# Attention scores and their bias issued two banks at a time instead of four

### What is the reference?

```python
scores = jnp.einsum('bhqd,bhkd->bhqk', q, k)
rel = rel_emb[clip(pos[None, :] - pos[:, None], -32, 32) + 32]
scores = scores + jnp.einsum('bhqd,qkd->bhqk', q, rel)
attn = softmax(where(causal, scores, -1e18), axis=-1)
ctx = jnp.einsum('bhqk,bhkd->bhqd', attn, v) + jnp.einsum('bhqk,qkd->bhqd', attn, rel)
```

### What was edited?

`scores` now takes the four tiles of a part as two groups of two: the scores of two tiles (`two_heads`), then their bias, then the scores and the bias of the other two. The waits on the ring are the same for each tile, but those of the third and fourth tile now stand behind the bias of the first two.

```diff
-                for r in range(first, first + 4):
+                for r in (first, first + 2):
+                    two_heads(i, rnd, k, half, part, r)
+                    if r == 0:
+                        pe.wait_ge(s_bh if rnd == 1 else s_bl, (i + 1) * BG)
+                    for r in (r, r + 1):
+                        add_bias(r, BH[k], rnd == 1, s_r1)
+                        if rnd == 2:
+                            add_bias(r, BL[k], True, s_r2)
+
+            def two_heads(i, rnd, k, half, part, first):
+
+                for r in (first, first + 1):
                     if r >= RING:
                         pe.wait_ge(s_mx if rnd == 1 else s_ex, i * 24 + r - RING + 1)
...
                             mm(dst[:, x * P:(x + 1) * P], KG[k][rows, g, P:S], QG[k][rows, g, P:S],
                                start=(x == 0), stop=False, skip_group_check=True)
-                if first == 0:
-                    pe.wait_ge(s_bh if rnd == 1 else s_bl, (i + 1) * BG)
-                for r in range(first, first + 4):
-                    add_bias(r, BH[k], rnd == 1, s_r1)
-                    if rnd == 2:
-                        add_bias(r, BL[k], True, s_r2)
```

### What does the profiler show before the change?

The page is one execution under the profiler, slowest core; times in us unless marked ns, Lnnn a source line. Parts: engine busy times, 40 slices in busy tenths (PEclk is TensorE's granted clock), DMA queues, the critical chain, the costliest instruction groups (busy, mean ns, idle before and its releaser), DMA issues.

```text
span 899.7 us, 26099 instructions
## 1 busy us (share of the span) xinstructions
PE 829.2 (92%) x10422; PEld 568.0 (63%) x10422; DVE 580.5 (65%) x1609; ACT 374.6 (42%) x727; POOL 267.0 (30%) x265
## 2 busy tenths in 40 slices
PE   4789899999988979999999999989989899999996
PEld 3576456666645635555555565545566689999886
DVE  8587776666778987677786877876554523333315
ACT  3573122222257215536254362646745334444430
POOL 2580000000376401021110211204677334555440
PEclk9787999999979856978979789798999999999999
DMA  7700333247006851141342413313231447777838
GB/s 202 300 5 0 102 105 103 103 134 248 12 1 189 275 171 57 28 109 28 101 87 62 108 31 99 72 32 73 61 94 48 153 140 226 219 226 225 221 111 269
DMA packets 107696, 108.68 MB, mean 121 GB/s; under 512 B 48620, under 2 KB 93500, under 8 KB 106652
## 3 DMA queue, kind: packets, MB, share of 16 engines
q1 hardware_dynamic: 103052, 97.92, 38.1%
q0 software_dynamic: 4544, 9.35, 3.0%
HBM read 82.25 MB, written 44.78 MB: 141 GB/s over the span
## 4 chain that ended last, share of the span: by engine, by line
PE 67%; DVE 12%; DMA 7%; issue 4%; ACT 4%; SPq 3%; POOL 3%; POOLq 0%; DVEq 0%; ACTq 0%
PE bank L2003 7%; PE bank L2234 7%; PE bank L2244 7%; PE bank L1837 5%; PE bank L1826 5%; PE bank L1838 5%; PE bank L1894 5%; PE bank L1920 4%; DVE sb_arena L1426 3%; PE bank L1943 3%; PE bank L1975 3%; PE bank L2164 3%; DMA expert_results<-sb_arena 2%; ACT sb_arena L981 2%; PE bank L1925 2%
## 5 line engine op out<-in xcount | busy, mean ns | idle before, releaser
L1426 DVE TRANSPOSE_TENSOR_REDUCE sb_arena<-bank 128x16 f32<-128x512 f32 x192 | 120.3, 685 | 27.1 <-PE bank L1943 26.1
L981 ACT ACTIVATE sb_arena<-bank 128x512 f32<-128x512 f32 x192 | 99.3, 607 | 46.3 <-PE bank L1943 46.3
L1072 ACT ACTIVATE sb_arena<-bank,sb_arena 128x256 f32<-128x256 f32 x156 | 65.2, 470 | 93.5 <-PE bank L2234 92.7
L810 POOL DMA_INDIRECT expert_results<-sb_arena x78 | 74.7, 957 | 92.9 <-DVE sb_arena L1690 80.4
L905 ACT ACTIVATE sb_arena<-bank 128x512 f32<-128x512 f32 x64 | 38.2, 597 | 139.0 <-PE bank L1838 139.0
L1826 PEld LDWEIGHTS bank<-sb_arena 128*128 128x128 f32 x512 | 67.0, 194 | 40.6 <-issue 27.9
L2234 PE MATMUL bank<-sb_arena 128*128 128x256 f32 x312 | 78.4, 396 | 2.0 <-DVE sb_arena L1686 1.8
L1826 PE MATMUL bank<-sb_arena 128*128 128x128 f32 x512 | 69.5, 279 | 9.0 <-DVE sb_arena L1252 9.0
L2244 PE MATMUL bank<-sb_arena 128*128 128x128 f32 x624 | 76.1, 276 | 0.0
L1252 DVE TENSOR_TENSOR sb_arena<-sb_arena,bank 128x512 f32<-128x512 f32 x64 | 43.7, 684 | 46.8 <-ACT sb_arena L905 46.7
L2244 PEld LDWEIGHTS bank<-sb_arena 128*128 128x128 f32 x624 | 73.1, 193 | 0.0
(11 more groups left out here) (261 smaller groups left out, 1396.9 us busy)
## 6 DMA issues: line engine op xcount, KB each, us to landing
sb_arena<-in_w SPq DMA_DIRECT2D x39, 578.0 KB
dispatched_rows<-in_padding SPq DMA_DIRECT2D x8, 2064.0 KB, 9.6
sb_arena<-dispatched_rows SPq DMA_DIRECT2D x39, 129.0 KB, 2.2
sb_arena<-q_parts SPq DMA_DIRECT2D x8, 512.0 KB, 6.0
sb_arena<-k_parts SPq DMA_DIRECT2D x8, 512.0 KB, 7.2
context_rel<-sb_arena SPq DMA_DIRECT2D x256, 8.0 KB
sb_arena<-expert_results SPq DMA_DIRECT2D x16, 256.0 KB, 6.1
q_parts<-sb_arena SPq DMA_DIRECT2D x24, 128.0 KB, 2.9
```

The lines of the kernel that those rows point to most:

```text
L810: nc.gpsimd.indirect_dma_start(yD[:, :], bass.IndirectOffsetOnAxis(ap=rid[:, k, r:r + 1], axis=0), YS[:, k, r, :], None).then_inc(s_yo[k], 16)
L981: nc.scalar.activation(dst, src, ACT.Exp).then_inc(s_ex, 1)
L1426: v.tensor_reduce(dst.rearrange("p h b -> p (h b)"), bank[r % RING][:, :].rearrange("p (b c) -> p b c", c=32), AX, ALU.max, apply_transpos ...
```

### How long did it take before?

| | |
|---|---|
| median of 3 runs (lowest to highest) | 897.82 us (892.47 to 897.89) |
| profiled execution: its own time / span | 901.54 us / 899.7 us |
| mean granted TensorE clock | 0.902 |
| PE busy | 829.2 us (92%) |
| DVE busy | 580.5 us (65%) |
| ACT busy | 374.6 us (42%) |

### What was predicted before the run?

TensorE was taken as busy nearly throughout a middle pair and pacing round 2 after the change; 7 x (+1.5 - 0.4) = +7.7 us, less about 1.5 us in the first pair, net +6: 904 us, range 889 to 917 us.

### What happened to the run time?

Change in run time: +3.0%.

| | before | changed |
|---|---|---|
| median (lowest to highest, runs) | 897.86 us (892.47 to 902.27, 10) | 924.42 us (920.07 to 930.88, 10) |
| ratio | | 1.0297, 95% interval 1.0263 to 1.0331 |
| span of the profiled execution | 899.7 us | 918.5 us |

A forecast was written before the change was run, and what follows sets the result against it.

The forecast's parts named there:

- the filling and emptying between scores and bias: On TensorE: said to be most of the 0.54 us turn over four tiles, hidden only by four row groups together.
- Two turns of two tiles take 0.9 to 1.0 us, 0.4 us more a part: Scores and bias on TensorE: estimated 0.9 to 1.0 us for two turns, against 0.54 us for one over four tiles.
- Round 1 loses 1.2 to 1.8 us a pair: Round 1, middle pairs: last three parts, bound by TensorE, lose 0.4 us each, earlier ones 0 to 0.3 us.
- a thing that might help: Round 2's clock of 0.70: steadier work might lift it, one of the ways named to come out faster.
- Round 2 gains 0.3 to 0.5 us a pair: Round 2: gain of 0.3 to 0.5 us a pair, mainly at the change to the next round, with earlier first maxima.
- the pace of 2.3 to 2.6 us a part: Round 2 after the change: TensorE sets the pace, some 2.3 to 2.6 us a part, against ScalarE's 2.61 us today.
- The first pair's round 1 gains 1.5 us: First pair, round 1: no other work for TensorE; gains about 1.5 us as VectorE runs without gaps.
- The last pair is even: Last pair: predicted to neither gain nor lose time.
- the 7.7 us of the forecast: Seven pairs, each losing 1.5 us in round 1 and gaining 0.4 us in round 2: +7.7 us.

The follow-up runs named there:

- first trace: The profiled execution of the changed kernel, two groups of two tiles in both rounds, against the kernel before: 920.32 us.
- second trace: The changed kernel run once more, unaltered, against the kernel before: median 924.16 us, ratio 1.0346; the traced execution took 926.09 us.

### Why the prediction had the direction and not the size

**The main cause.** The change made each part of the scores take two turns of scores and bias on TensorE in place of one, and a turn costs nearly the same however few tiles it serves: 0.54 us for four tiles, 0.50 us for two, 0.49 us for one, at full clock. There are 96 parts (8 pairs, two rounds, six parts of four tiles), so the second turns are 96 x 0.46 = 44 us more of TensorE's time, and TensorE is the engine that has almost none to spare (it waited 0.7 us of 20.1 in a first round). With one tile at a time the kernel took 1072.6 us; with two in the first part of each round put back to four 914.9 us; with all waits for the ring moved ahead of the turns, so that nothing is handed on earlier and nothing waits for the ring between the two turns, it still took 923.3 us, where the change takes 924.2.

**What half clock adds.** At full clock little of this shows. Where no part of round 1 but the first was at half clock, it took 1.4 us more (22.9 us against about 21.5), and a second round at full clock took 0.6 us less or better (14.68 and 15.23 us against 15.83), since ScalarE had set the pace there: about 0.8 us a pair. The traces of both kernels have stretches at half clock in nearly every pair. Before, they fell on the first part of round 1 and on the later parts of round 2, which ScalarE paced. There half clock cost little: the first part of round 2 took 2.29 us at full clock (pairs 2 to 7) and 2.61 us at half (the first pair). With two turns it takes 2.38 and 3.17 us. The second part of round 1 takes 2.44 us at full clock and 4.24 us at half with two turns, 2.58 and 3.51 us with one (the 3.51 in the kernel that has two turns in round 2 only). So the second turn costs most where the clock is at half, and the more parts TensorE paces, the more of the half clock is paid for.

**Why a turn doesn't shrink.** The four tiles of a part use four different groups of 32 rows, and their matmuls run side by side. In a turn one group still has to pass its own two scores of 256 columns. The scores' share of a turn is 0.32 us at full clock and 0.54 us at half (the bias starts so long after them). Halving the clock thus adds 0.22 us, so about 0.22 us of the 0.32 us follow the clock and the other 0.10 us do not. As an estimate, the 0.22 us are the 512 columns of one group at one column a cycle (512/1.2 - 512/2.4 = 213 ns by the two clock levels). By this estimate most of the scores' share is the work of one group, rather than, as the prediction had it, the filling and emptying between scores and bias. Taking tiles out of a turn leaves groups of rows empty, no more. A change of shape may add to it: between the last weight load of the scores (32x128) and the first of the bias (32x32) the load path stands idle for 0.21 us, while relative scores (32x32 too) follow the bias at once. Weight loads and matmuls of the second round after:

```profile
377.31 0.12 PEld L1931 LDWEIGHTS bank<-sb_arena 32*128 32x128 bf16 x4
...
377.63 0.14 PEld L1948 LDWEIGHTS bank<-sb_arena,sb_identb 32*32 32x32 bf16 x16 [0.21 <-issue]
377.64 0.26 PE L1948 MATMUL bank<-sb_arena,sb_identb 32*32 32x128 bf16 x8
377.69 0.86 PEld L1894 LDWEIGHTS bank<-sb_arena 32*32 32x32 bf16 x32
377.69 0.27 PE L1894 MATMUL bank<-sb_arena 32*32 32x64 bf16 x2
377.70 0.25 PE L1948 MATMUL bank<-sb_arena,sb_identb 32*32 32x128 bf16 x8
...
378.76 0.23 PEld L1936 LDWEIGHTS bank<-sb_arena 32*128 32x128 bf16 x8 [0.21 <-ACT sb_arena L981]
...
379.10 0.14 PEld L1948 LDWEIGHTS bank<-sb_arena,sb_identb 32*32 32x32 bf16 x16
```

The relative scores start at 377.69, with bias matmuls on either side of them. The Trainium skill (TensorEngine Tiling (Array Packing), Key Properties) says that changing the tiling mode, and not just the tile, drains the engine; the trace agrees as far as these rows go: a gap in the loads of 0.21 us, or 0.11 us, where the shape changes, and none where it stays. The 0.11 us is that of a part whose scores are four matmuls of 128 columns a tile: its loads take 0.23 us in place of 0.12, and the bias starts 0.34 us after the scores all the same. So the gap is largely the scores' own time; how much of it is a drain was not separated by an experiment.

**The steps of the prediction, one by one.**

- "Two turns of two tiles take 0.9 to 1.0 us, 0.4 us more a part": right, 1.00 us, 0.46 us more, at full clock. The reason given for it, filling and emptying, fits less well than the columns of one group, as said above.
- "Round 1 loses 1.2 to 1.8 us a pair": right at full clock. Where no part but the first was at half clock, round 1 went from about 21.5 us to 22.9 us. The mean went up by 2.3 us in one trace and 3.1 us in the other, because the second part of round 1 often runs at half clock in the changed kernel and takes 4.24 us then in place of 2.44. In the trace of the kernel before it ran at full clock in all of the pairs 2 to 8. This is the first step that was missed: the clock was only looked at as a thing that might help, and the sum has no term for work of TensorE at half clock.
- "Round 2 gains 0.3 to 0.5 us a pair": on average 0.06 to 0.13 us. At full clock it gained more than forecast, 0.6 to 1.1 us. At half clock TensorE's two turns and the relative scores take longer than ScalarE's chain did (parts of up to 3.33 us against 2.61), and the gain goes back. The sum mixed the two levels: ScalarE's 2.61 us a part was read where the clock was at half, and the turn of 0.54 us where it was full.

```profile
core 0: us, PE busy (x) PEld busy (x) DVE busy (x) ACT busy (x) POOL busy (x), PEclk, DMA share, GB/s
383.40:386.00 2.60, 2.60 (x113) 2.16 (x112) 1.37 (x3) 2.06 (x4) 0.00 (x0) 0.50 0.15 20
402.20:402.80 0.60, 0.60 (x32) 0.29 (x30) 0.00 (x0) 0.42 (x1) 0.00 (x0) 1.00 0.28 63
```

Nor does the pace of 2.3 to 2.6 us a part follow from its terms, 0.99 us of relative scores and 0.9 to 1.0 us of turns, which make 1.9 to 2.0. The parts took 1.92 to 2.79 us at full clock in most cases (3.22 us in the second part, which has other work too) and 2.55 to 3.33 us at half.
- "The first pair's round 1 gains 1.5 us": it lost 0.9 us in one trace and gained 0.5 us in the other. VectorE did run without gaps (parts of 2.39 us in place of 2.85 to 2.96), and the first five parts took 2.7 us less together. But in the first trace TensorE then waited 1.1 us for the next pair's keys and 3.5 us for a copy within SBUF (2.5 us before), so that little or nothing of it was kept. The pair's second round, at half clock, took 1.4 us more.
- "The last pair is even": with its first round it lost 4.8 and 6.0 us. Of these 1.8 and 3.4 us lie in its first round, 3.0 and 2.7 us between its second round's start and the first expert tile. That round shares TensorE with transposes and routing in float32, and half clock falls on that work: from the first bias to the last it took 20.7 and 24.8 us in place of 17.9, to 615.4 us (in the second trace some 4 us of this came back before the first expert tile). The turns alone don't explain it, since with two turns in every part and the ring waits put ahead of them the last pair took 138.2 us, as long as before. The same 16 matmuls of the routing took 1.96 us before and 3.58 us after. The last pair's second round, TensorE, before:

```profile
607.39 1.96 PE L2066 MATMUL bank<-sb_arena 33*128 33x8 f32 x16
609.28 0.41 PE L1920 MATMUL bank<-sb_arena 32*128 32x256 bf16 x8
609.62 0.37 PE L1943 MATMUL bank<-sb_arena,sb_identb 32*32 32x128 bf16 x32
```

and in the second trace of the changed kernel:

```profile
634.63 3.58 PE L2071 MATMUL bank<-sb_arena 33*128 33x8 f32 x16
638.14 0.61 PE L1931 MATMUL bank<-sb_arena 32*128 32x256 bf16 x4
638.68 0.42 PE L1948 MATMUL bank<-sb_arena,sb_identb 32*32 32x128 bf16 x16
639.04 0.61 PE L1931 MATMUL bank<-sb_arena 32*128 32x256 bf16 x4
639.58 0.43 PE L1948 MATMUL bank<-sb_arena,sb_identb 32*32 32x128 bf16 x16
```

A turn for four tiles took 0.64 us there at full clock (609.28 to the transposes at 609.92); now there are two of 0.90 us.

**The size.** Forecast was +6 us, measured was +26.6 us. By the terms of the forecast, in us, where the last row runs to the first expert tile:

| | forecast | first trace | second trace |
|---|---|---|---|
| round 1 of pairs 2 to 8 | +10.5 | +15.8 | +22.0 |
| round 2 of pairs 1 to 7 | -2.8 | +0.6 | +1.1 |
| round 1 of the first pair | -1.5 | +0.9 | -0.5 |
| round 2 of the last pair | 0 | +3.0 | +2.7 |

As an estimate, the first two rows at the 0.8 us a pair of full clock would be 7 x 0.8 = 5.6 us, near the 7.7 us of the forecast; they measured 16.4 and 23.1 us, so some 11 to 17 us are what the stretches of half clock cost more than before. That rests on one trace before and two after. The mean clock itself fell little: 0.910 over seven runs before, 0.900 over twelve of the changed kernel, among which 0.016 less went with 10.6 us more, so the fall would stand for some 6 us. Runs of both kernels at nearly the same mean clock still differ by about 20 us (0.905 and 0.909: 920.1 and 920.3 us changed; 0.907, 0.907 and 0.908: 896.4, 902.4 and 900.0 us before). So more half clock is the smaller part of it; the larger is the added turns themselves and that half clock now falls on work that TensorE paces. The shares of these two are estimates. Why it falls where it does in the changed kernel is open: the stretches lie elsewhere in each trace of it, and no run here set them on purpose.

**The two halves.** With two banks in round 1 only the kernel took 906.5 us against 897.5, with two banks in round 2 only 911.4 us; neither half is worth having. The first of the two differences is 1.1%.

### What carries over to other kernels?

Where small matmuls are packed side by side on groups of rows, a batch takes as long as its fullest group, so cutting the batch in two nearly doubled its cost here (0.54 to 1.00 us): read the length of a batch from the timeline, not from its share of the matmuls. Handing work on earlier pays only if the engine that hands it on has time to spare; here it had 0.7 us in 20. A stretch at half clock is cheap while another engine paces and dear once TensorE does, so a sum made at full clock needs a second one for half clock.

### What did the runs show of the hardware?

- The turn of one, two and four tiles at full clock took 0.49, 0.50 and 0.54 us in round 1. At half clock the turn of two tiles took 0.77 us in round 1 and 0.90 us in round 2, with twice the bias matmuls.
- Time and mean granted clock moved together in one and the same kernel: over twelve executions of the changed one from 0.909 and 920.3 us to 0.893 and 930.9 us.
- A first part of round 2 that ScalarE paces took 2.29 us at full clock and 2.61 us at half; the same part with two turns, 2.38 and 3.17 us.
- With one tile at a time the second rounds took 28.2 us in place of 15.8, most of it at half clock, with the same matmuls in another order; the mean granted clock of that kernel was 0.831 against 0.902 before.
